# Node pass of a four-layer graph network: other PSUM banks and other engine orders

**Profiler page.** How to read it: one execution, slowest core, us unless ns; L and a number is a source line. 1 busy time by engine, 2 the same in 40 slices (tenths; PEclk the granted TensorE clock), 3 DMA queues, 4 the chain that set the end, 5 groups by cost and what they waited for, 6 DMA issues and landing times. The chain is left out here.

```text
span 2703.2 us, 46895 instructions
## 1 busy us (share of the span) xinstructions
PE 2210.4 (82%) x14558; PEld 1839.5 (68%) x14558; DVE 1962.5 (73%) x2890; ACT 1780.6 (66%) x3704; POOL 1627.8 (60%) x1214
## 2 busy tenths in 40 slices
PE   5999989999996999968986898888968888733343
PEld 4888988898895777746665777777746666523332
DVE  5898878888885566647885999888948988823232
ACT  4787878887884777755664777766748888711111
POOL 5886756767613334337875555784037777468887
PEclk9999999999998999979997999999979999955555
DMA  3665554555445888867876777787547777543332
GB/s 100 148 135 141 143 136 133 142 142 140 131 123 151 247 254 253 243 169 168 209 200 137 169 170 164 199 217 192 145 105 191 204 199 198 160 112 100 106 95 59
DMA packets 331065, 434.50 MB, mean 161 GB/s; under 512 B 120074, under 2 KB 176224, under 8 KB 330821
## 3 DMA queue, kind: packets, MB, share of 16 engines
q1 hardware_dynamic: 210516, 367.58, 47.8%
q0 software_dynamic: 120000, 63.45, 13.2%
q10 hardware_dynamic: 304, 0.49, 0.1%
HBM read 245.89 MB, written 186.16 MB: 160 GB/s over the span
## 5 line engine op out<-in xcount | busy, mean ns | idle before, releaser
L1646 POOL DMA_INDIRECT acc<-combined,first_ x100 | 213.3, 2133 | 135.2 <-DMA acc<-combined,first_ 84.2
L444 PE MATMUL banks<-mats,g_hT 128*125 128x256 f32 x1000 | 261.2, 384 | 0.1
L1711 POOL DMA_INDIRECT em_yd<-acc,idx x100 | 140.8, 1408 | 166.7 <-POOLq L107 136.5
L464 PE MATMUL banks<-mats,g_zT 128*125 128x128 f32 x2000 | 239.2, 273 | 0.0
L464 PEld LDWEIGHTS banks<-mats,g_zT 128*125 128x125 f32 x2000 | 228.4, 188 | 0.2 <-issue 0.2
L737 POOL DMA_INDIRECT gin_xs<-x,from_ x100 | 124.4, 1244 | 165.6 <-DMA x_of_src<-gin_xs 141.6
L581 DVE TENSOR_REDUCE g_ss<-g_sq 125x4 f32<-125x1024 f32 x125 | 151.5, 1212 | 93.8 <-ACT g_sq L508 66.4
L508 ACT ACTIVATE g_sq<-banks 125x512 f32<-125x512 f32 x250 | 144.4, 593 | 107.6 <-PE banks L444 69.9
L444 PEld LDWEIGHTS banks<-mats,g_hT 128*125 128x125 f32 x1000 | 190.4, 190 | 27.7 <-issue 0.7
L376 POOL DMA_INDIRECT g_xd<-in_x,idx x100 | 128.4, 1284 | 126.2 <-PE banks L479 99.4
L525 ACT ACTIVATE g_zT<-banks,cols 128x500 f32<-128x500 f32 x250 | 179.0, 775 | 13.6 <-remote 7.0
(11 more groups left out here) (356 smaller groups left out, 7120.6 us busy)
## 6 DMA issues: line engine op xcount, KB each, us to landing
x<-g_x SPq DMA_DIRECT2D x125, 224.0 KB
g_x<-in_xT SPq DMA_DIRECT2D x100, 250.0 KB
acc<-g_zero SPq DMA_DIRECT2D x101, 224.0 KB
gin_x<-x SPq DMA_DIRECT2D x50, 448.0 KB
h<-gin_hr SPq DMA_DIRECT2D x50, 448.0 KB
al_h<-h SPq DMA_DIRECT2D x50, 448.0 KB
al_x<-x SPq DMA_DIRECT2D x50, 448.0 KB
out<-al_out SPq DMA_DIRECT2D x50, 448.0 KB
```

What stands on the lines that cost most here:

```text
L444: m = nc.tensor.matmul(bank[0:P, 256 * j:256 * j + 256], HT[q % 2][:, c:c + P], K.W1c, start=False, stop=j == 1)
L464: m = nc.tensor.matmul(pO[q % 2][0:P, D * j:D * j + D], ZT[q % 2][:, h, P * j:P * j + P], K.W2[:, h, :], start=False, stop=j == R - 1 and ...
L1646: pool.indirect_dma_start(out=K.acc, out_offset=bass.IndirectOffsetOnAxis(ap=K.first[:, g, r:r + 1], axis=0), in_=CR[:, g, r * D:r * D + D ...
L1711: pool.indirect_dma_start(out=YD[k % 4][:, r, :], out_offset=None, in_=K.acc, in_offset=bass.IndirectOffsetOnAxis(ap=K.dst[:, k, r:r + 1], ...
```

**Timings so far.**

| what | before |
|---|---|
| median of 3 runs | 2699.44 us (2683.0 to 2708.01) |
| the profiled execution, its own time | 2705.03 us |
| its span in the profile | 2703.2 us |
| TensorE busy | 2210.4 us (82%) |
| VectorE busy | 1962.5 us (73%) |
| ScalarE busy | 1780.6 us (66%) |
| GpSimd busy | 1627.8 us (60%) |
| first and last scaling of an output of the node pass start at | 1471.2 and 1991.9 us |

**Task.**

```python
# layer 1: h is its hidden product, x its input
h = (h - mean) * rsqrt(var + BN_EPS) * gamma + beta      # over all nodes
x = layernorm(x + (x + relu(h)))                         # 2x + relu(..)
# layer 2, a node without edges: a constant row is added
x = layernorm(x + (softplus(b_o1) - log 2) @ W_o2 + b_o2)
# layer 3, a node without edges: the mean over neighbours is 0
h3 = relu(bl1 + x @ W1r.T)
x = layernorm(x + bl2 + h3 @ W2r.T)
```

**Change tried.** The eight PSUM banks are dealt out anew: the transposes of h keep one bank, the products that turn back (`pA`) get one instead of two, the transposes of x3 (`pX`) one instead of two, `hidden` one, and the outputs (`pC`) two pairs of banks in turn instead of one pair. The lists of TensorE, ScalarE and VectorE are put in new orders; `turn_x3` lags by 2 instead of 1, `log_a` by 1 instead of 0, `reduce_c` by 3 instead of 2 and `apply_c` by 4 instead of 3. SyncE's and GpSimd's lists stay.

```diff
--- before.py
+++ after.py
@@ -1192,8 +1192,8 @@
         if k < self.count:
             t, K = 2 * k + h, self.K
             past(pe, self.ht, t)
-            past(pe, self.done, k - 1)
-            bank = self.pC[0:P, 512 * h:512 * h + 512]
+            past(pe, self.done, k - len(self.pC))
+            bank = self.pC[k % len(self.pC)][0:P, 512 * h:512 * h + 512]
             self.nc.tensor.matmul(bank, K.ones3[:, 0:P], K.bias_s[:, :], start=True, stop=False)
             for j in range(R):
                 o = bank[:, D * j:D * j + D]
@@ -1248,7 +1248,7 @@
 
     def square_c(self, act, k):
         if k < self.count:
-            self.nc_.square(act, k, self.pC[0:P, :], self.cs, 2)
+            self.nc_.square(act, k, self.pC[k % len(self.pC)][0:P, :], self.cs, 2)
 
     def log_c(self, act, k):
         if k < self.count:
@@ -1300,7 +1300,7 @@
         if k < self.count:
             past(dve, self.nc_.root, k)
             past_slot(dve, self.stored, k - 3, 32)
-            self.nc.vector.tensor_tensor(self.OUT[k % 3][:, :, :], self.pC[0:P, :].rearrange("p (r d) -> p r d", r=2 * R), self.nc_.times(k),
+            self.nc.vector.tensor_tensor(self.OUT[k % 3][:, :, :], self.pC[k % len(self.pC)][0:P, :].rearrange("p (r d) -> p r d", r=2 * R), self.nc_.times(k),
                                          ALU.mult).then_inc(self.done, 1)
 
 
@@ -1314,7 +1314,7 @@
 
     ctx = ExitStack()
     with ctx:
-        n = Nodes(nc, K, out, "al", ctx, 0, count, (K.ps[0], K.ps[1:3], K.ps[3:5], K.ps[5], K.pairs[3]))
+        n = Nodes(nc, K, out, "al", ctx, 0, count, (K.ps[0], K.ps[1:2], K.ps[2:3], K.ps[3], K.pairs[2:4]))
 
         with nc.Block() as block:
             block.gpsimd(side)
@@ -1336,23 +1336,23 @@
 
             @block.tensor
             def _(pe):
-                steps(count, [(0, on(n.turn, pe, 0)), (0, on(n.turn, pe, 1)), (2, on(n.hidden, pe, 0)), (0, on(n.turn_back, pe, 0)),
-                              (0, on(n.turn_back, pe, 1)), (2, on(n.hidden, pe, 1)), (2, on(n.second, pe, 0)), (2, on(n.second, pe, 1)),
-                              (1, on(n.turn_x3, pe, 0)), (1, on(n.turn_x3, pe, 1))])
+                steps(count, [(0, on(n.turn, pe, 0)), (2, on(n.turn_x3, pe, 0)), (2, on(n.turn_x3, pe, 1)), (2, on(n.hidden, pe, 0)),
+                              (0, on(n.turn, pe, 1)), (0, on(n.turn_back, pe, 0)), (2, on(n.hidden, pe, 1)), (2, on(n.second, pe, 0)),
+                              (0, on(n.turn_back, pe, 1)), (2, on(n.second, pe, 1))])
 
             @block.scalar
             def _(act):
                 nc.scalar.preload_act_table_set("natural_log_exp_and_others")
-                steps(count, [(1, on(n.exp_a, act)), (0, on(n.relu_b, act, 0)), (2, on(n.copy_x3, act, 0)), (2, on(n.copy_x3, act, 1)),
-                              (3, on(n.log_c, act)), (3, on(n.exp_c, act)), (0, on(n.relu_b, act, 1)), (2, on(n.relu_h, act, 0)),
-                              (1, on(n.square_b, act)), (2, on(n.relu_h, act, 1)), (1, on(n.log_b, act)), (1, on(n.exp_b, act)),
-                              (0, on(n.square_a, act)), (2, on(n.square_c, act)), (0, on(n.log_a, act))])
+                steps(count, [(2, on(n.copy_x3, act, 0)), (1, on(n.log_a, act)), (1, on(n.exp_a, act)), (0, on(n.relu_b, act, 0)),
+                              (2, on(n.copy_x3, act, 1)), (2, on(n.relu_h, act, 0)), (0, on(n.relu_b, act, 1)), (1, on(n.square_b, act)),
+                              (3, on(n.log_c, act)), (2, on(n.relu_h, act, 1)), (3, on(n.exp_c, act)), (1, on(n.log_b, act)),
+                              (1, on(n.exp_b, act)), (0, on(n.square_a, act)), (2, on(n.square_c, act))])
 
             @block.vector
             def _(dve):
-                steps(count, [(1, on(n.apply_a, dve)), (1, on(n.add_alone, dve)), (3, on(n.apply_c, dve)), (0, on(n.residual, dve, 0)),
-                              (1, on(n.reduce_b, dve)), (0, on(n.residual, dve, 1)), (1, on(n.apply_b, dve)), (0, on(n.reduce_a, dve)),
-                              (2, on(n.reduce_c, dve))])
+                steps(count, [(4, on(n.apply_c, dve)), (1, on(n.apply_a, dve)), (1, on(n.add_alone, dve)), (0, on(n.residual, dve, 0)),
+                              (3, on(n.reduce_c, dve)), (1, on(n.reduce_b, dve)), (0, on(n.residual, dve, 1)), (1, on(n.apply_b, dve)),
+                              (0, on(n.reduce_a, dve))])
 
 
 def edges_first(nc, K, CR, rounds):
```

**After the run.** New time over old: 1.0173, so slower.

The changed kernel takes 2749.0 us (median of 10 runs) beside 2699.6 us before (10 runs): the ratio is 1.0173, with a 95% interval of 1.0137 to 1.0208. It is slower by some 49 us.

A forecast was written before the change was run, and what follows sets the result against it. TensorE was to bound quiet steps at 10.1 us, with the late load setting the turn. Quiet steps -1 us, those under the scatter-adds +2, those beside the gathers +7: together +8 us, so 2707 us, between 2684 and 2732.

The forecast's parts named there:

- VectorE's wait for the square: Node pass, quiet steps: VectorE idles 0.86 us of each 10.29 us step; the change was to remove this.
- the single bank for the transposes of x3: TensorE's second transpose waits for ScalarE's copy, 0.58 us plus about 0.25 us of hand-overs; TensorE becomes limit at 10.1 us.
- the 7.4 us that a load had to spare: SyncE queue, quiet steps: a load's slack before TensorE's turn, gone when the output is scaled some 7.7 us later.
- the term for what a late load costs: Node pass: -0.1 us per quiet step, +0.1 under the scatter-adds, about +0.5 beside the gathers; together +8 us.
- The 8 us from store to landed load: SyncE queue: a store starts at 1924.68 and the load behind it has nearly landed 8 us later.
- The strongest way to a faster end: Node pass: loads land in time after all, 37 quiet steps gain 0.2 us and crowded ones 0.5, giving 2685 us.

**Why the prediction missed the size.**

The forecast was 2707 us, 8 us more than before and within 1% of it; the changed kernel took 49 us more. The main cause: the new order scales an output a step later, SyncE's queue holds the store until then, and the load of the next pair, queued behind the store, lands after TensorE wants it. TensorE waited 44.8 us for such loads between 1480 and 1960 us of the profiled execution, where the kernel before shows no such wait, and it ran at half clock behind the longer stops. With the store moved one place later in SyncE's list and nothing else, the changed kernel took 2680.7 us instead of 2749.0 us, a gain of 0.4% on the kernel before instead of a loss of 1.7% (the kernel before took 2691.4 us beside the one and 2699.6 us beside the other); with the store of the old kernel held to nearly the same point, one VectorE operation later, that kernel took 2763.4 us instead of 2691.4 us. Both directions show it.

- That VectorE's wait for the square (0.86 us a step) goes, and that the single bank for the transposes of x3 makes a step of 10.1 us with TensorE as its limit: right. Undisturbed steps take 10.09 us, and the second transpose waits 0.83 us for the copy, which is what was forecast. It is nearly all the idle time that TensorE has: with the store moved one place later, it was busy for 192.6 of 210 us under the scatter-adds, and 0.83 us in each of some 20.8 steps is 17.3 us.
- That the 7.4 us that a load had to spare before TensorE's turn are used up by a store that comes some 7.7 us later: right as a mechanism, as the two runs that moved the store show; a hold of some 5 us on the store of the old kernel, short of the spare time, cost nothing that could be measured (2690.0 against 2691.4 us).
- What failed is the term for what a late load costs: +0.1 us for a step under the scatter-adds, -0.1 us in a quiet one, 0.5 us beside the gathers, +8 us together. By VectorE's operations, nine a step, the step went from 10.2 us (185 in 210 us, 1480 to 1690) to 11.5 us (165) under the scatter-adds, from 11.5 us (141 in 180 us, to 1870) to 12.7 us (128) beside the gathers, and from 10.1 us (80 in 90 us, to 1960) to 11.9 us (68) in the last stretch: 1.2 to 1.8 us a step in all three. The 1.8 us are not those of quiet steps, as the changed kernel still writes out gathered rows up to 1915.68; its six steps from 1937.12 to 2002.64, with no write-outs left, took 10.9 us each, 0.6 us more than the 10.29 us of before.
- The term was too small for three reasons. The 8 us from store to landed load were read in one quiet step and taken for all: in the changed kernel the eleven late turns between 1470 and 1690 us, under the scatter-adds, started 8.7 to 11.1 us after the store that their load stood behind, and the three late ones in quiet steps 8.5 to 9.2 us. Beside the gathers the queue issues one or two write-outs of gathered rows between the store and the load: in the eight late turns between 1740 and 1925 us the load started 2.3 to 4.3 us after the store instead of 0.9 us, and the turn 9.3 to 12.1 us after it. And the clock was left out. A step with a wait of 1.51 us grew by 3.3 us (13.43 against 10.09 us), as the granted clock then stood at 0.50 for 3 us; so did one with a wait of 1.24 us and no write-out in the queue, by 3.0 us (13.06 us), with the clock at 0.50 again. Steps with waits of 0.67 and 0.73 us grew by 0.8 and 0.9 us only, at full clock.
- An estimate from the stretches: mean clocks of 0.96, 0.91 and 0.92 over 210, 180 and 90 us are about 64 us at half clock, against 22 us before (0.94 in the middle stretch). Of each such us up to half is lost, so at most some 21 us of the loss is the clock's, beside 44.8 us of waiting, less what the shorter steps give back. No run separated the clock, the wait and the write-outs.
- The strongest way to a faster end that the prediction gave, loads in time after all and 14 us gained, is what moving the store brought: 2680.7 against 2691.4 us, 11 us. It needed one edit more than the change had.

The Trainium skill (TensorE: Matmul & The Clock Gate, Loop structure matters more than you think) shows a loop with a long DMA wait ahead of every matmul as the one in which they run cold. The trace agrees, with short waits and not in every step: clock 0.50 behind the wait of 1.51 us, 1.00 behind that of 0.67 us.

The Trainium skill (DMA: Bandwidth & Descriptors, Rules for kernel authors) advises issuing a DMA early and waiting on it late. The runs agree: 2749.0 us with the load behind the late store, 2680.7 us with the load nearly a step earlier.

**What to carry to other kernels.**

When a stage moves to a later step, follow what its semaphore releases in every queue: an in-order queue with a store ahead of a load makes the load as late as the store's data, and whatever else stands between the two makes it later still. Measure the load's landing in each stretch, under its own traffic, and price a late one as the wait plus up to half of the time at half clock behind it. Moving the store one place back in the list cost nothing here (the kernel before took 2689.7 us with it and 2691.4 us without) and turned a loss of 1.7% into a gain of 0.4% (0.1 to 0.7%).

**What the runs showed of the hardware that was not expected.**

TensorE's granted clock fell to half after a stop of only 1.51 us that was followed by one of 0.77 us, in a loop that was otherwise full: it was 1.00 in the slice of 1925, 0.79 in the next, 0.50 in the three after it, and 1.00 again in the slice of 1930. It fell again behind stops of 1.24 and 0.77 us, with no write-out in the queue:

```profile
1989.80 0.65 PE L1163 MATMUL banks<-ident,al_h 125*128 125x125 f32 x4 [1.24 <-DMA al_x<-x]
...
1991.64 1.06 PE L1181 MATMUL banks<-ident,al_b 125*128 125x125 f32 x4 [0.77 <-ACT al_x3T L1216]
```

```profile
1993.00:1994.00 1.00, 1.00 (x2) 0.23 (x1) 0.97 (x2) 0.33 (x1) 0.00 (x0) 0.50 0.80 180
```

Stops of 0.73 and 0.77 us in one step left it at 1.00, and the kernel before stopped 1.01 us in every quiet step, and its clock stayed at 1.00.
